# Attention spread over the shared MLP and the experts, with expert blocks of 256 and 384 columns and four weight slots

### Which function is being tuned?

```python
xn = layernorm(x)                                   # 2048 x 1024 for each core
# attention: q, k, v and the output are low-rank (32 harmonics), 16 heads of 64
res = xn @ basis.T ; proj = res @ (amp * cos(phase)).T
attn = softmax(q @ k.T / 8) @ v ; attn_out = low_rank(attn)
# mixture: 8 experts, top 2 of softmax(xn @ gate_w.T), weights normalised, times 2.5
expert_e = (silu(xn @ w_gate[e]) * (xn @ w_up[e])) @ w_down[e]      # F = 1408
shared   = (silu(xn @ sw_gate) * (xn @ sw_up)) @ sw_down            # F = 2816
out = x + attn_out + sum_e combine[:, e] * expert_e + shared
```

### What was edited?

There is now one sequence of items, `make_seq`, for all of attention, shared MLP and experts: the shared MLP on tokens 0 to 1023 with 60 attention steps, the eight experts with 156, the shared MLP on tokens 1024 to 2047 with the remaining 40. An expert has room for 640 tokens (5 tiles, blocks of 256 and 384 columns), and there are six overflow units instead of four. All products of the sequence use the two banks `p_f`. Each step's scores stand directly ahead of the values of the step before. All weights go through four slots of 1024 x 1408 bf16, the shared ones twice. Unused slots of a tile are skipped by the scatter; before, they were added into spare rows. The kept weights are no longer cleared. The routing tables are made in 8 rounds rather than 16, with broadcast operands, and the division of the attention sums is cut into four parts. Transposed expert rows leave their banks by VectorE instead of ScalarE, and the experts' silu goes by tanh instead of the silu function.

```diff
-MAIN_T = 8
-OV = 4
+NHALF = 1024
+MAIN_T = 5
+CAP = MAIN_T * 128
+BLK = ((0, 256), (256, 384))
+OV = 6
...
-XN = 8
+XN = 4
 YN = 4
+STEPS_A = 60
+STEPS_B = 156
...
+def with_steps(items, first, count, state):
...
+        while done < count and t >= at - 1e-6 and it[0] in ("G", "EG", "D", "XT", "ED"):
+            st = first + done
+            out.append(("S", st))
+            if st:
+                out.append(("V", st - 1))
...
+    for u in range(E):
+        for blk in range(2):
+            for c in range(NFM):
+                b += [("EG", u, blk, c), ("EU", u, blk, c)]
+        for t in range(MAIN_T):
+            b += [("ED", u, t, 0), ("ED", u, t, 1)]
+            if u + 1 < E:
+                b.append(("XT", u + 1, t))
...
+    W = [at(f"W{b}", [128, NC8 * FE], BF16, W0 + 22528 * b) for b in range(4)]
...
+            def reload(wt):
+                g.wait_ge(pe_done, M["pe", "item", spent(wt)])
...
+                load(wt)
...
+            for u in range(E):
...
+                for m in "GUD":
+                    keep((m, u))
+                if u + 1 < E:
+                    gathers(u + 1)
+                nxt = weights.index(("D", u)) + 2
+                reload(weights[nxt])
+                reload(weights[nxt + 1])
...
+                for t in range(MAIN_T):
+                    scatter(tile0(u) + t)
+                reload(weights[nxt + 2])
...
+            def gated(it, wide):
+                v.wait_ge(act_done, M["act", "tanh", it])
...
+                v.scalar_tensor_tensor(silu_t[:, 0:wide], tanh_t[:, 0:wide], 1.0,
+                                       p_f[0][:, 0:wide], ALU.add, ALU.mult
...
+                elif it[0] == "ED":
+                    _, u, t, d = it
+                    a = tile0(u) + t
+                    if d == 0 and a >= YN:
+                        v.wait_ge(y_sent[a % YN], 16 * (a // YN))
...
+            def divide(q):
+                for j in range(4):
...
+                    v.reciprocal(sum_t[:, part], sum_t[:, part]).then_inc(vec_done, 1)
...
-            for st in range(NSTEP):
-                scores(st)
-                for it in plan[st]:
-                    item(it)
-                if st:
-                    values(st - 1)
...
+            for it in seq:
+                if it[0] == "S":
+                    scores(it[1])
+                elif it[0] == "V":
+                    values(it[1])
+                else:
+                    item(it)
```

More of the change, by code:

```diff
@@ L54, in tile0 @@
     return u * MAIN_T if u < E else E * MAIN_T + (u - E) * OV_T
[L57 to L103, removed]
-                break
-    plan[NSTEP] = down(3)
-    plan[NSTEP].insert(2, ("R", 3))
-    return plan
@@ new lines, in shared_products, with shared_down, merge @@
+def shared_products(h):
+    return [(m, h, p, c, k) for p in range(2) for c in range(NFM) for k in range(2)
+            for m in ("G", "U")]
+def shared_down(h):
+    return [("D", 8 * h + i, d, part) for i in range(8) for d in range(2) for part in range(3)]
+def merge(base, extra, first, gap, fits):
+    out, k = [], 0
+    for n, it in enumerate(base):
+        if k < len(extra) and n >= first + k * gap and fits(it):
+            out.append(extra[k])
+            k += 1
+        out.append(it)
+    return out + extra[k:]
@@ new lines, in starts_group, with cost_of @@
+def starts_group(it):
+    return it[0] in ("G", "EG", "XT", "RX", "R") or (it[0] == "D" and it[3] == 0) or \
+        (it[0] == "ED")
+def cost_of(it):
+    if it[0] in ("G", "U"):
+        return 1.75
+    if it[0] == "D":
+        return (1.75, 1.75, 1.3)[it[3]]
+    if it[0] in ("EG", "EU"):
+        return 0.9
+    return {"ED": 2.4, "XT": 0.5, "RX": 0.3, "R": 0.9}.get(it[0], 0.3)
+def with_steps(items, first, count, state):
+    total = sum(cost_of(it) for it in items)
+    gap = total / count
+    out, at, done = [], gap, 0
+    t = 0.0
+    for n, it in enumerate(items):
+        if state["r"] is not None and starts_group(it):
+            state["wait"] -= 1
+            if state["wait"] <= 0:
+                out.append(("R", state["r"]))
+                state["r"] = None
+        out.append(it)
+        t += cost_of(it)
+        while done < count and t >= at - 1e-6 and it[0] in ("G", "EG", "D", "XT", "ED"):
[3 more added lines that the diff above has]
+                out.append(("V", st - 1))
+                if st % 64 == 0:
+                    state["r"], state["wait"] = st // 64 - 1, 4
+            done += 1
+            at += gap
+            if t >= at:
+                break
+    assert done >= count - 1, (done, count)
+    return out, first + done
@@ new lines, in make_seq @@
+def make_seq():
+    seq = []
+    state = {"r": None, "wait": 0}
+    a = shared_products(0)
+    a = merge(a, [("PX",)], PX_AT, 1, starts_group)
+    a = merge(a, [("OH", j) for j in range(NT // 2)], OH_AT, OH_GAP, starts_group)
+    down = shared_down(0)
+    a += merge(down, [("XT", 0, t) for t in range(MAIN_T)], 12, 6, starts_group)
+    part, st = with_steps(a, 0, STEPS_A, state)
+    seq += part
+    b = []
+    for u in range(E):
[6 more added lines that the diff above has]
+                b.append(("XT", u + 1, t))
+    part, st = with_steps(b, st, STEPS_A + STEPS_B - st, state)
+    seq += part
+    c = shared_products(1)
+    c = merge(c, [("RX", i, d) for i in range(8) for d in range(2)], 8, 4, starts_group)
+    part, st = with_steps(c, st, NSTEP - st, state)
+    seq += part
+    while st < NSTEP:
+        seq += [("S", st), ("V", st - 1)]
+        st += 1
+    last = shared_down(1)
+    seq += last[:2] + [("V", NSTEP - 1)] + last[2:6]
+    seq += last[6:18] + [("R", 3)] + last[18:]
+    return seq
@@ L174, in build_once @@
[L174 to L185, removed]
@@ new lines, in build_once @@
+    ntil = at("ntil", [128, NTILE], I32, 6240)
+    idxWG = at("idxWG", [128, OV], I32, 6496)
+    idxO = at("idxO", [128, E], I32, 6528)
+    nblk = at("nblk", [128, 2 * E + OV], I32, 6560)
+    A0 = 6912
+    rk4 = at("rk4", [128, T], BF16, A0)
+    A = [at(f"A{qb}", [128, 4 * 512], BF16, A0 + 4096 + 4096 * qb) for qb in range(NTG)]
+    Pt = [at(f"Pt{b}", [128, 2048], BF16, A0 + 20480 + 4096 * b) for b in range(2)]
+    U = at("U", [128, 4 * 512], BF16, A0 + 28672)
+    sum_t = at("sum_t", [128, 512], F32, A0 + 32768)
@@ new lines, in build_once @@
+    tanh_t = at("tanh_t", [128, 512], F32, A0 + 34816)
+    silu_t = at("silu_t", [128, 512], F32, A0 + 36864)
+    resO = at("resO", [128, T], BF16, A0 + 38912)
+    X0 = A0 + 43008
+    xo = [at(f"xo{b}", [128, D], F32, X0 + 4096 * b) for b in range(2)]
+    N0 = X0 + 8192
+    xnT = at("xnT", [128, NC8 * NHALF], BF16, N0)
+    H0 = N0 + 16384
+    hS = at("hS", [128, NFS * NHALF], BF16, H0)
+    W0 = H0 + 45056
+    W = [at(f"W{b}", [128, NC8 * FE], BF16, W0 + 22528 * b) for b in range(4)]
+    L0 = W0 + 4 * 22528
@@ new lines, in sync @@
+            for i in range(8):
+                sum_rows("A", i, last_of("A", i))
+                if i + 2 < 8:
+                    residual_rows("A", i + 2, None)
+            e.wait_ge(pe_done, M["pe", "item", ("EU", E - 2, 1, NFM - 1)])
+            e.wait_ge(pe_done, M["pe", "item", ("XT", E - 1, MAIN_T - 1)])
+            e.wait_ge(xnU_sent, 16)
+            e.dma_start(xnT[:, :], xnT_h[:, :]).then_inc(xnT_back, 16)
+            for b in range(YN):
+                e.wait_ge(y_sent[b], 16 * E * MAIN_T // YN)
@@ L390, in sync @@
+            for i in range(2):
+                residual_rows("C", i, None)
+            for i in range(16):
+                sum_rows("C", i, last_of("C", i))
+                if i + 2 < 16:
+                    residual_rows("C", i + 2, None)
+            for b in range(2):
+                e.wait_ge(out_sent[b], 16 * 12)
+            e.wait_ge(rest_sent, 16)
             for b in range(YN):
@@ new lines, in reload @@
+            def reload(wt):
+                g.wait_ge(pe_done, M["pe", "item", spent(wt)])
+                old = weights[weights.index(wt) - 4]
+                if old[1] != "s" and old[1] < E:
+                    g.wait_ge(kept_sent[place[old][0]], 16 * kept_count[old])
+                load(wt)
+            kept_count = {}
+            kept_n = [0] * 4
+            for wt in weights:
+                if wt[1] != "s" and wt[1] < E:
+                    kept_n[place[wt][0]] += 1
+                    kept_count[wt] = kept_n[place[wt][0]]
@@ L521, in gpsimd, with scatter @@
-            g.wait_ge(pe_done, M["pe", "sc", 191])
+                        g.wait_ge(pe_done, M["pe", "item", ("XT",) + xt_of[a - XN]])
+                    gather(a, a % XN, xg, xg_in)
+            xt_of = {tile0(u) + t: (u, t) for u in range(E) for t in range(MAIN_T)}
+            def scatter(a):
+                if a < E * MAIN_T:
+                    g.wait_ge(vec_done, M["vec", "y", a, 1])
+                else:
+                    g.wait_ge(vec_done, M["vec", "y", a, 0])
+                    g.wait_ge(act_done, M["act", "y", a])
```

(227 more changed lines are left out.)

1055 lines of the change are left out of this document (460 added, 595 removed).

### What does the profiler show before the change?

How to read it: one execution, slowest core, us unless ns; L and a number is a source line. 1 busy time by engine, 2 the same in 40 slices (tenths; PEclk the granted TensorE clock), 3 DMA queues, 4 the chain that set the end, 5 groups by cost and what they waited for, 6 DMA issues and landing times.

```text
span 1821.3 us, 31858 instructions; the slowest of 8 cores (1778.8 to 1821.3 us)
## 1 busy us (share of the span) xinstructions
PE 1485.6 (82%) x11870; PEld 673.5 (37%) x11970; DVE 611.2 (34%) x1102; ACT 878.8 (48%) x807; POOL 370.1 (20%) x317
## 2 busy tenths in 40 slices
PE   1465877677889999999899987988889898989852
PEld 1232222122223333333233444545454444545452
DVE  5652454454631223333222113132232222233243
ACT  2544776445677667767666133324142322333253
POOL 3541000000100000001200023332323232322452
PEclk9865999888999999999999988988889898989755
DMA  4462675554893213324144286999999999995555
GB/s 128 101 138 76 151 136 125 123 115 87 180 160 78 70 64 47 49 30 55 37 84 137 75 147 127 170 162 173 178 171 153 185 163 165 161 152 104 93 87 101
DMA packets 152660, 215.78 MB, mean 118 GB/s; under 512 B 21558, under 2 KB 115766, under 8 KB 150464
## 3 DMA queue, kind: packets, MB, share of 16 engines
q0 software_dynamic: 85632, 148.73, 51.5%
q1 hardware_dynamic: 58560, 63.97, 11.8%
q10 hardware_dynamic: 8320, 1.05, 0.4%
HBM read 270.04 MB, written 158.33 MB: 235 GB/s over the span
## 4 chain that ended last, share of the span: by engine, by line
PE 70%; DVE 13%; ACT 5%; issue 5%; DMA 3%; another core or an unknown queue 1%; POOL 1%; DVEq 0%; POOLq 0%; ACTq 0%; SPq 0%
PE p_f L1537 16%; PE p_sc L1672 14%; PE p_f L1566 8%; PE p_f L1703 4%; PE p_sc L1583 4%; PE p_sc L1703 4%; PE p_pv L1597 4%; DVE hT L1256 3%; ACT Pt L1348 3%; PE p_sm L1601 2%; PE p_pv L1672 2%; PE p_sm L1672 2%; DVE sum_t L1222 2%; PE p_f L1640 2%
## 5 line engine op out<-in xcount | busy, mean ns | idle before, releaser
L1348 ACT ACTIVATE Pt<-p_sc,bias 128x2048 bf16<-128x2048 f32 x256 | 503.6, 1967 | 257.4 <-PE p_sc L1583 249.8
L1537 PE MATMUL p_f<-xnT,gring 128*128 128x512 bf16 x1408 | 360.1, 403 | 36.9 <-DVE accT L1009 23.2
L1537 PEld LDWEIGHTS p_f<-xnT,gring 128*128 128x128 bf16 x1408 | 129.7, 102 | 220.7 <-issue 106.0
L1672 PE MATMUL p_sc<-xT,wG 128*128 128x0 bf16 x1216 | 162.8, 265 | 50.4 <-DVE hT L1256 21.6
L1256 DVE TENSOR_TENSOR hT<-sg,p_sc 128x512 bf16<-128x512 bf16 x152 | 104.5, 688 | 248.8 <-PE p_sc L1672 199.7
L566 POOL DMA_INDIRECT out<-y,idxS x80 | 125.3, 1566 | 285.0 <-issue 149.7
L1566 PE MATMUL p_f<-Dw,hS 128*128 128x512 bf16 x704 | 166.8, 383 | 0.1
L1672 PE MATMUL p_sc<-xT,wU 128*128 128x0 bf16 x1216 | 154.1, 258 | 8.8 <-issue 8.8
L1394 ACT ACTIVATE xT<-p_f 128x1024 bf16<-128x1024 bf16 x80 | 81.7, 1024 | 158.8 <-PE p_f L1640 142.3
L412 POOL DMA_DIRECT2D gring<-sw_gate x22 | 19.6, 891 | 624.2 <-PE p_f L1537 516.8
L515 POOL DMA_INDIRECT xg<-xn,idxG x80 | 80.9, 1012 | 313.4 <-PE p_f L1640 285.9
(11 more groups left out here) (268 smaller groups left out, 1552.3 us busy)
## 6 DMA issues: line engine op xcount, KB each, us to landing
wG<-w_gate POOLq DMA_DIRECT2D x8, 2816.0 KB
wU<-w_up POOLq DMA_DIRECT2D x8, 2816.0 KB
wD<-w_down POOLq DMA_DIRECT2D x8, 2816.0 KB
gring<-sw_gate POOLq DMA_DIRECT2D x22, 512.0 KB, 7.1
gring<-sw_up POOLq DMA_DIRECT2D x22, 512.0 KB, 8.9
kept_g<-zeros SPq DMA_DIRECT2D x4, 2816.0 KB, 11.7
kept_u<-zeros SPq DMA_DIRECT2D x4, 2816.0 KB, 11.5
kept_d<-zeros SPq DMA_DIRECT2D x4, 2816.0 KB, 13.1
```

The source lines that it names most:

```text
L1348: s.activation(Pt[st % 2][:, :], p_sc[:, :], AF.Exp, scale=0.125, bias=bias[:]).then_inc(act_done, 1)
L1537: mm = t.matmul(p_f[m][:, :], gring[k % 3][:, w0:w0 + 128], xnT[:, kc * T + tg * 512: kc * T + tg * 512 + 512], start=(kc == 0), stop=(kc ...
L1672: mm = t.matmul(pb[m].shape_from_register(sh_blk), w[b][:, c * FE + cf * 128: c * FE + cf * 128 + 128], xTu(u)[:, x0:x0 + 512].shape_from_ ...
```

### What were the times without the change?

| | before |
|---|---|
| time, median of 3 runs | 1828.94 us (1825.65 to 1831.72) |
| the profiled execution's own time | 1823.04 us |
| its span, slowest core (core 3) | 1821.3 us |
| spans of the eight cores | 1778.8 to 1821.3 us |
| PE / DVE / ACT / POOL busy | 82% / 34% / 48% / 20% |
| mean granted TensorE clock, core 3 | 0.888 |
| moved by DMA | 215.78 MB |
| chain that ended last | PE 70%, DVE 13%, ACT 5%, issue 5%, DMA 3% |

### What happened to the run time?

Run time went up by 5.7%.

| | before | after |
|---|---|---|
| time, median of 10 runs | 1827.64 us (1823.69 to 1852.9) | 1936.15 us (1919.67 to 1966.23) |
| ratio, 95% interval | | 1.0567 (1.0531 to 1.0602), slower |
| the profiled execution's own time | 1823.04 us | 1956.31 us |
| its span, slowest core | 1821.3 us (core 3) | 1954.7 us (core 2) |
| its span on core 3, which is read below | 1821.3 us | 1916.6 us |

In some executions cores are granted a lower clock and the time is some per cent longer; the ratios leave these out, the medians do not. In the profiled execution after, core 2 took 19 us more than in any execution that the ratio uses, so I read both kernels on core 3, whose 1916.6 us lie within its own range there (1869.6 to 1923.2).

A forecast was written before the change was run, and what follows sets the result against it. TensorE was taken to bound the merged stage, TensorE and transfers together the expert stage. From 1829 us, minus 144 and 35, plus 32, 104 and 56, the forecast was 1842 us, between 1755 and 1900 us.

The forecast's parts named there:

- the side: Whole kernel: slower than before, chance 0.52, against 0.40 for faster and 0.08 for the same.
- the smaller blocks: Expert stage: two nearly equal blocks and three tiles fewer save 18 us an expert, 144 us in all.
- the gating chain: Experts: tanh, gating and next gate product on two shared banks outlast 256 columns of matmul; 4 us an expert, 32 us added.
- scatters held behind the weights: Expert stage: two 2.88 MB weight loads queued ahead of each expert's scatters cost 13 us an expert, 104 us added.
- routing, reciprocal, earlier values: Merged stage: shorter routing frees most of the 23 us wait for accT, reciprocal and values a little more; 35 us saved.
- two more overflow units: Overflow stage: units run empty at about 28 us each, so six instead of four add 56 us.
- The way to the other side: Expert stage: scatters not held up, so 104 us shrink to about 15; ends near 1755 us; faster had chance 0.40.

### Why was the prediction right on the side and the queue, and wrong on the time?

The change made the kernel 5.7% slower, 1936 us, where 1842 us were forecast in a range up to 1900. The main cause of the loss is the order of GpSimd's queue: each expert's scatters are issued behind 5.8 MB of the next expert's weights. With the down weights issued after the scatters (called the new order below) and nothing else changed, the kernel took 1811 us: 125 us less, and 0.981 (0.972 to 0.990) of the kernel before. So the one instruction's place is more than the whole loss. That the time came out above the range, though, is due to another step: the smaller blocks, counted as a gain of 144 us less 32 for the gating chain, gave no gain at all.

An attention step costs TensorE 0.87 us. This is read from its instructions in order of time, in the kernel with the new order, from the scores to the next expert product:

```profile
757.59 0.40 PE L1823 MATMUL p_sc<-A,rk 32*128 32x512 bf16 x4
757.92 0.40 PE L1837 MATMUL p_pv<-Pt,rv 128*32 128x512 bf16 x4
758.14 0.39 PE L1841 MATMUL p_sm<-Pt,ones 128*32 128x512 bf16 x4
758.46 2.78 PE L1795 MATMUL p_f<-xT,W 128*128 128x0 bf16 x24
```

The 156 steps that moved into the experts are thus 136 us by estimate, taken off one stage and put on the other; the products of a step are spaced alike in the kernel before (705.36, 705.59, 705.91 us). The two rows below that use the 136 us are what is left over between stages, not the result of a run of their own. The terms on core 3 are:

| term | forecast | measured | how |
|---|---|---|---|
| scatters held behind the weights | +104 | +107 | expert stage 930.4 against 823.2 with the down weights after the scatters |
| smaller blocks and fewer tiles, less the gating chain | -144 + 32 = -112 | +23 | 823.2 - 136 - 664.7 |
| routing, reciprocal, earlier values | -35 | -86 | 669.4 + 136 - 891.2 |
| two more overflow units | +56 | +53 | 154.7 - 102.0 |
| prologue | 0 | -2 | 161.5 - 163.1 |
| sum | +13 | +95 | 1916.6 - 1821.3 |

**The scatters behind the weights: the mechanism right, the closeness of the number partly luck.** The forecast was that two loads hold the queue 34 us while four y buffers cover 26 us, which leaves 8 us; 13 us an expert were taken, after a scatter of that length in the kernel before. The scatter of expert 0's first tile took 36.8 us from issue to landing on core 3, VectorE wanted its buffer after 22.9 us, and the wait was 14.0 us. Over the experts VectorE waited 87 us in 8 times for such a scatter there, and 138 us on the slowest core, so the 107 us of core 3 are less than the slowest core paid: by the medians of the two kernels the order costs 125 us. The Trainium skill, "DMA: Bandwidth & Descriptors", section "Queues, rings and completion order", says of the queues of SyncE and ScalarE that on each DMA engine descriptors are consumed in the order of their ring. In GpSimd's queue this trace shows the same: 7.24 MB were moved in the 42 us from the issue of the first load until TensorE ran again, and the scatter issued behind the two loads landed near their end.

**The smaller blocks: the step that failed.** The step was that each expert's nearly empty second block costs its time in the chain, 12.7 us, and that equal blocks save this and more, 18 us an expert, at 4 us for the longer gating. TensorE's instructions in order of time, kernel before, show what it was made of:

```profile
1262.51 0.34 PE L1672 MATMUL p_pv<-xT,wG 128*128 128x0 bf16 x8
1262.71 0.34 PE L1672 MATMUL p_sm<-xT,wU 128*128 128x0 bf16 x8
...
1265.36 0.35 PE L1672 MATMUL p_pv<-xT,wG 128*128 128x0 bf16 x8 [1.50 <-DVE hT L1256]
...
1271.58 0.35 PE L1672 MATMUL p_sc<-xT,wG 128*128 128x0 bf16 x8 [1.36 <-DVE hT L1256]
```

and VectorE's in the same stretch:

```profile
1264.52 0.69 DVE L1256 TENSOR_TENSOR hT<-sg,p_sm 128x512 bf16<-128x512 bf16 x1 [1.47 <-ACT sg L1374]
1265.31 1.51 DVE L1256 TENSOR_TENSOR hT<-sg,p_sc 128x512 bf16<-128x512 bf16 x2
```

Eight narrow products take 0.20 us, so the 22 groups of the block are 4.4 us of TensorE, 35 us for eight experts; the rest is waiting for ScalarE and VectorE, which in this kernel evacuate 512 columns whatever the real width is, at 0.6 and 0.7 us each. In the whole expert stage of core 3, once the 136 us of the steps are taken off, TensorE's busy time fell by 34 us (600.8 before, 702.5 - 136 with the new order), about those 35 us. But its time without a product did not fall: it rose by 57 us, from 63.9 to 120.7. The block's waits went, and longer ones came in their place: before, the gate and up products had six banks, and in the first block of this expert, from 1244 us on, not one wait is listed; now all gate products share one bank and all up products another. With the new order, so without the late scatters, TensorE still waited 46 us for the gated tile, 16 us for the product tile and 35 us for transposed rows to leave those banks, 97 us in all, where the forecast had 32 us. Leaving tanh out of the experts in the kernel with the new order took 39 us off, so the chain through ScalarE is a real part of it. The waits for the transposed rows were in no term of the forecast: they leave the same two banks through VectorE. No run gave the products more banks or the transposed rows back to ScalarE, so that these two set the other waits is read from the trace and not tested.

**Routing and the merged stage: right in sign, too small.** The forecast was that a shorter routing frees most of the 23 us that the shared products waited for accT, the routing's running sums, and that the smaller changes bring this to 35 us. Those 23 us are gone, but beside them the scores before had waited 44 us for the exponential of the step before. With steps spread thinner (60 over 349 us, where there had been one each 3.3 us), that wait is 3 us after. The forecast had counted the first wait and not the second. Together they are 64 of the 86 us; no run took these parts of the change one by one, so the rest stays open. Against them stands a new wait that no term had: the first expert's first gather was issued behind two weight loads, took 37.7 us to land, and TensorE stood still 15.9 us for it (13.3 us in the new order, which leaves this as it is). The sum of the terms is off by 82 us: the blocks' 135 less this 51, less 2 in the small rows.

**Overflow units: right.** The forecast was 56 us for two more; the stage took 154.7 us for six against 102 for four. With four instead of six the changed kernel took 1883 us, 54 us less.

**The way to the other side** was named as the scatters not being held up, with a time near 1755 us. They are held up unless the order is changed; and with the order changed the kernel takes 1811 us, because the gain expected from the blocks is not there.

### What carries over to other kernels?

In a queue that is served in order, a small transfer that somebody waits for must be issued ahead of the bulk that nobody needs yet: here the down weights, issued last, still had 65 us until their first use, and the scatter's buffer was wanted after 23. Before taking a short stretch of the chain as saved, split it into the engine's work and its waits, since a wait for evacuation moves to whatever comes next on the same bank. A DMA share that falls (0.94 to 0.58) says nothing about who waits for the queue at the moments when it is full.

### What was not expected of the hardware?

The stall cost more than its length. After 12.3 us without work TensorE ran the next 24 products in 5.29 us; groups of 24 in expert 0's first block, ahead of the stall, took 2.82 us on core 2. The ratio of 1.9 is near that between the levels of 1.2 and 2.4 GHz, and the granted clock (the third column from the end) of three stretches of core 3, in the stall, just behind it and later, shows the lower level and then the upper:

```profile
616.00:626.00 10.00, 0.00 (x0) 0.00 (x0) 0.77 (x2) 0.00 (x0) 0.00 (x0) 0.50 1.04 182
628.90:634.20 5.30, 5.28 (x28) 3.44 (x28) 0.84 (x2) 0.38 (x1) 4.22 (x6) 0.50 1.21 183
660.00:700.00 40.00, 36.76 (x335) 22.62 (x333) 15.30 (x29) 21.75 (x23) 0.00 (x0) 1.00 0.01 1
```

With the new order and pauses of 1 to 2 us instead, the same group still took 4.29 us, at a granted clock of 0.64. Over the expert stage the clock was 0.92 with the stall and 0.98 without, and busy time 720 against 702 us for the same 5872 instructions. The Trainium skill, "TensorE: Matmul & The Clock Gate", section "What's actually happening", says that the array gets half of its pulses after it has been idle; these rows agree.

One thing stays open. After the stalls that I followed in order of time, ScalarE and VectorE stood still for some 4 to 8 us more (13.2 us at the longest), which the profile puts down to another core or an unknown queue (VectorE, for the product tile hT: 29.5 us in 5 times on core 3, 5.4 us in 2 times with the new order). Most of it went away with the stall; what it was, no run tells.
